# Routed experts of a mixture layer: granules of 128 rows in places of 512, 256 and 128, tokens stationary in the 128-row places, and weight loads skipped where the ring already holds the expert

## What was changed

The granule that experts are filled by is 128 rows in place of 256. The list has 12 places of 512 rows, 8 of 256 and 8 of 128: 28 places with 72 tiles, in the order of two interleaved streams, one for each half of the ring. Places whose turn has no tokens still run on padding. In a place of 128 rows the tokens are the stationary operand and the weights move, 512 columns at a time, in two halves of the hidden width; the product comes out with tokens on the partitions, so it is written to HT, transposed by TensorE through PCD, and copied to HU by ScalarE before the down product. Rows are gathered into one of two sets of buffers in place of one. Where the place two before it has the same expert, the indices of the three weight gathers are set beyond the bound, so that nothing is moved. The arithmetic on the counts is longer (five parts in place of four).

```diff
-GR = 256
-NGRAN = 2 * S // GR + NE - 1
-NPAIR = 15
-NSHORT = NGRAN - 2 * NPAIR
+
+
+
+
+GR = 128
+NLONG, NMID = 12, 8
+MID0, SHORT0 = 4 * NLONG, 4 * NLONG + 2 * NMID
+NSHORT = 2 * S // GR + NE - SHORT0
 PAD = 512
-PLACES = []
-for _i in range(NPAIR):
-    PLACES.append((2 * _i, 4))
-    if _i in (1, 3, 4, 6, 8, 9, 11, 13, 14):
-        PLACES.append((2 * NPAIR + sum(1 for _p in PLACES if _p[1] == 2), 2))
+STREAMS = ("LLLLSLLSLLLLLL", "SSSMMMMSMMMMSS")
+
+
+def _places():
+    at = {"L": 0, "M": MID0, "S": SHORT0}
+    tiles = {"L": 4, "M": 2, "S": 1}
+    pos = []
+    for stream in STREAMS:
+        pos.append([])
+        for kind in stream:
+            pos[-1].append((at[kind], tiles[kind]))
+            at[kind] += tiles[kind]
+    assert at == {"L": MID0, "M": SHORT0, "S": SHORT0 + NSHORT}
+    return [p for pair in zip(*pos) for p in pair]
+
+
+PLACES = _places()
 NPL = len(PLACES)
 TILE0 = [sum(_p[1] for _p in PLACES[:_s]) for _s in range(NPL + 1)]
 
-
-
-assert 2 * TC * BATCHES[-1][0] > NE * (2 * GR - 1)
-
-
-MC_K512, MC_EOFF, MC_REV, MC_E8, MC_GI = 0, 8, 16, 24, 32
-MC_GH, MC_GL, MC_P, MC_NH = MC_GI + NGRAN, MC_GI + 2 * NGRAN, MC_GI + 3 * NGRAN, MC_GI + 3 * NGRAN + 1
+HIDS = [2 if _p[1] == 1 else 8 for _p in PLACES]
+HID0 = [sum(HIDS[:_s]) for _s in range(NPL + 1)]
...
-            a(("hid", 4), ("meta", 0), ("hid", 5), ("hid", 6), ("meta", 1), ("hid", 7), ("down", 0),
-              ("meta", 2), ("down", 1), ("down", 2), ("meta", 3), ("down", 3))
+            a(("hid", 4), ("meta", 0), ("hid", 5), ("hid", 6), ("meta", 1), ("hid", 7), ("meta", 2),
+              ("down", 0), ("meta", 3), ("down", 1), ("meta", 4), ("down", 2), ("down", 3))
...
+    XLN2 = sbuf("XLN2", NTT * D, of=second)
     XT1 = sbuf("XT1", 8 * TC, of=second)
+    HT = sbuf("HT", D, of=second)
...
+    def row_set(s):
+
+        if s and s % 2 == 0:
+            return 1, s - 2 if s > 2 else None
+        return 0, max(s - 2, 0) if s else None
+
+    def row_slot(s, t):
+        return (XLN, XLN2)[row_set(s)[0]][:, t * D:(t + 1) * D]
+
+    def shorts(s):
+
+        return sum(1 for p in PLACES[:s] if p[1] == 1)
+
+    def ahead(s):
+
+
+        n = PLACES[s + 1][1] if s < NPL - 1 else 0
+        return range(min(2, n)), range(min(2, n), n)
...
+        def hidden_short(half, wg, wu, src):
+
+            for cols, w, signal in ((0, wg, pe_h), (512, wu, pe_u)):
+                chain(PAIR[half][:, cols:cols + 512],
+                      [(src[:, k * TC:k * TC + 128], w[:, k * D + half * 512:k * D + half * 512 + 512])
+                       for k in range(8)], signal)
...
+            short = nt == 1
+            for fm in range(HIDS[s]):
+                n = NCH * 8 + HID0[s] + fm
                 if fm < 2:
                     if s == 0:
                         pe.wait_ge(dve_add, NCH * 4 - 1 + fm)
@@ -658,11 +710,23 @@
                     pe.wait_ge(act_xtx, TILE0[s + 1])
                     pe.wait_ge(ring_in[3 * s % 6], 16 * (s // 2 + 1))
                     pe.wait_ge(ring_in[(3 * s + 1) % 6], 16 * (s // 2 + 1))
-                hidden(n, fm, RING[3 * s % 6], RING[(3 * s + 1) % 6], XT[s % 2], cols)
-                if 0 < s < NPL - 1 and fm >= 8 - PLACES[s + 1][1]:
-                    tpx(s + 1, fm - 8 + PLACES[s + 1][1])
+                if short:
+                    hidden_short(fm, RING[3 * s % 6], RING[(3 * s + 1) % 6], XT[s % 2])
+                else:
+                    hidden(n, fm, RING[3 * s % 6], RING[(3 * s + 1) % 6], XT[s % 2], n_of(s))
+                    if 0 < s < NPL - 1 and fm >= 8 - PLACES[s + 1][1]:
+                        tpx(s + 1, fm - 8 + PLACES[s + 1][1])
+            hu = NCH * 8 + HID0[s]
+            if short:
+                for t in ahead(s)[0]:
+                    tpx(s + 1, t)
+                pe.wait_ge(dve_hu, hu + 2)
+                pe.wait_ge(dve_y, TILE0[s] - 1)
+                transposes(PCD[:, 0:512], HT, pe_ht)
+                for t in ahead(s)[1]:
+                    tpx(s + 1, t)
+                pe.wait_ge(act_ht, shorts(s) + 1)
             pe.wait_ge(ring_in[(3 * s + 2) % 6], 16 * (s // 2 + 1))
-            hu = NCH * 8 + s * 8
             for tl in range(nt):
                 last = tl == nt - 1
                 acc = PB if last else (PA if tl == 1 else PCD)
@@ -670,10 +734,10 @@
                     pe.wait_ge(dve_y, TILE0[s] - 1)
                 elif tl == 2:
                     pe.wait_ge(dve_y, TILE0[s] + 1)
-                if tl == 0:
+                if tl == 0 and not short:
                     pe.wait_ge(dve_hu, hu + 7)
-                down(acc, RING[(3 * s + 2) % 6], tl, (dve_hu, hu + 8) if tl == 0 else None)
-                if s == 0:
+                down(acc, RING[(3 * s + 2) % 6], tl, (dve_hu, hu + 8) if tl == 0 and not short else None)
...
-            for fm in range(8):
-                silu(NCH * 8 + s * 8 + fm, fm, n_of(s))
-                if 0 < s < NPL - 1 and fm >= 8 - PLACES[s + 1][1]:
+            nt = PLACES[s][1]
+            for fm in range(HIDS[s]):
+                silu(NCH * 8 + HID0[s] + fm, fm, TC if nt == 1 else n_of(s))
+                if nt > 1 and 0 < s < NPL - 1 and fm >= 8 - PLACES[s + 1][1]:
                     tpx(s + 1, fm - 8 + PLACES[s + 1][1])
+            if nt == 1:
+                for t in ahead(s)[0]:
+                    tpx(s + 1, t)
+                act.wait_ge(pe_ht, shorts(s) + 1)
+                xt_copy(HU, PCD[:, 0:512], 0, act_ht)
+                for t in ahead(s)[1]:
+                    tpx(s + 1, t)
             if s == 0:
-                for t in range(NTT):
+                for t in range(PLACES[1][1]):
                     tpx(1, t)
...
+                fence(v.tensor_copy(EF[:, 0:1], F1[:, :]))
+
+                tick.up(v.memset(IN[:, 0:2], 0.0))
+                fence(v.tensor_tensor(IN[:, 2:NPL], EF[:, 2:NPL], EF[:, 0:NPL - 2], OP.is_equal))
                 p = METAC[:, MC_P:MC_P + 1]
-                tick.up(v.tensor_scalar(WIDX[:, :], EP, 128.0, p, OP.mult, OP.add))
-                tick.up(v.tensor_scalar(TI4[:, :], XP, 0.25, p, OP.mult, OP.add))
-                v.tensor_scalar(TI2[:, :], XP, 0.5, p, OP.mult, OP.add).then_inc(dve_meta, 1)
+                fence(v.tensor_scalar(EF, EF, 128.0, p, OP.mult, OP.add))
+                tick.up(v.scalar_tensor_tensor(WIDX[:, :], IN, float(NE * 128), EF, OP.mult, OP.add))
+                for nt in (4, 2):
+                    tick.up(v.tensor_scalar(TI[nt][:, :], XF, 1.0 / nt, p, OP.mult, OP.add))
+                v.tensor_scalar(TI[1][:, :], XF, 1.0, p, OP.mult, OP.add).then_inc(dve_meta, 1)
...
+        def hidden_short(n, s, half):
+            v.wait_ge(act_silu, n + 1)
+            v.wait_ge(pe_u, n + 1)
+            if half == 0:
+                v.wait_ge(pe_ht, shorts(s))
+            v.tensor_tensor(HT[:, half * 512:(half + 1) * 512], SSB[:, 0:512],
+                            PAIR[half][:, 512:1024], OP.mult).then_inc(dve_hu, 1)
...
         def rows(s):
             pool.wait_ge(tab_in[s % 3], 16 * (s // 3 + 1))
+            rs, held = row_set(s)
             for t in range(PLACES[s][1]):
-                if s:
-                    pool.wait_ge(pe_tpx, TILE0[s])
+                if held is not None:
+                    pool.wait_ge(pe_tpx, TILE0[held + 1])
 
 
                 pool.indirect_dma_start(
-                    out=xslot(t), out_offset=None, in_=xl_d[:, :],
+                    out=row_slot(s, t), out_offset=None, in_=xl_d[:, :],
                     in_offset=bass.IndirectOffsetOnAxis(
                         ap=tab(s)[:, 2 * t:2 * t + 1], axis=0),
-                    bounds_check=last_token, oob_is_err=False).then_inc(row_in[t], 16)
+                    bounds_check=last_token, oob_is_err=False).then_inc(row_in[rs][t], 16)
...
                 if kind == 2:
                     pool.wait_ge(pe_down, NCH * 4 + TILE0[before + 1])
                 else:
-                    pool.wait_ge(pe_u if kind else pe_h, NCH * 8 + before * 8 + 8)
+                    pool.wait_ge(pe_u if kind else pe_h, NCH * 8 + HID0[before + 1])
                 pool.wait_ge(ring_in[q % 6], 16 * (q // 6))
-            g = PLACES[s][0]
             pool.indirect_dma_start(
                 out=RING[q % 6][:, :], out_offset=None, in_=eb_d[kind][:, :],
                 in_offset=bass.IndirectOffsetOnAxis(
-                    ap=FIDX[:, 0:1] if s == 0 else WIDX[:, g:g + 1], axis=0)
+                    ap=FIDX[:, 0:1] if s == 0 else WIDX[:, s:s + 1], axis=0),
+                bounds_check=last_weight, oob_is_err=False
```

More of the change, by code:

```diff
@@ L79, in _host_consts @@
     e = np.arange(NE)
-    g = np.arange(NGRAN)
-    mc[:, MC_K512:MC_K512 + 8] = 2 * GR * (e + 1)
+    pos = np.array([p[0] for p in PLACES])
+    mc[:, MC_K512:MC_K512 + 8] = 4 * GR * (e + 1)
     mc[:, MC_EOFF:MC_EOFF + 8] = S * e
@@ L84, in _host_consts @@
     mc[:, MC_E8:MC_E8 + 8] = e
-    mc[:, MC_GI:MC_GI + NGRAN] = g
-    mc[:, MC_GH:MC_GH + NGRAN] = g // 2 - 1
-    mc[:, MC_GL:MC_GL + NGRAN] = g % 2
```

(154 more changed lines are left out.)

11 lines of the change are left out of this document (5 added, 6 removed).

## The program it belongs to

```python
D, E, K = 1024, 8, 2                     # width, experts, experts per token; x is (8, 4096, 1024)
xn = layernorm(x)
q, k, v = xn @ Wq.T, xn @ Wk.T, xn @ Wv.T
mem = cumsum(fft(k) * fft(v), axis=tokens)
x = x + ifft(mem * conj(fft(q))).real
xf = layernorm(x)
shared = (silu(xf @ sw_gate) * (xf @ sw_up)) @ sw_down
gate = softmax(xf @ gate_w); topw, topi = top_k(gate, 2); topw /= topw.sum()
routed = sum over the 2 chosen e of topw_e * (silu(xf @ ew_gate[e]) * (xf @ ew_up[e])) @ ew_down[e]
x = x + shared + routed
```

## Baseline

| what | value |
|---|---|
| runs of the kernel, us | 1947.4 (median of 3), 1929.48 to 1973.95 |
| profiled execution, its own time | 1945.76 us |
| span of its slowest core (core 0) | 1944.2 us, the cores 1909.9 to 1944.2 |
| PE busy, whole span | 1716.0 us (88%) |
| DVE, ACT, POOL busy | 42%, 25%, 33% |
| DMA moved | 325.35 MB, mean 167 GB/s |
| granted TensorE clock of core 0, mean | 0.949 |

### One profiled run, no edit

One profiled execution on the slowest core, in us unless ns is written; L12 is line 12 of the kernel. 1 busy time (PEld: TensorE's weight loads), 2 busy tenths in 40 slices (PEclk: granted clock), 3 DMA queues, 4 the chain that ended last, 5 costly groups with the idle time before them and its releaser, 6 DMA issues.

```text
span 1944.2 us, 26246 instructions; the slowest of 8 cores (1909.9 to 1944.2 us)
## 1 busy us (share of the span) xinstructions
PE 1716.0 (88%) x9238; PEld 852.0 (44%) x9238; DVE 821.5 (42%) x1315; ACT 493.1 (25%) x712; POOL 632.9 (33%) x660
## 2 busy tenths in 40 slices
PE   5879999989769698889859999999999998999997
PEld 2334444444324243443324554554454545454454
DVE  4558585877528457586332222221222221222222
ACT  3534242433224133242111121212111211221120
POOL 0254242423424225163322322242234213322421
PEclk9989999999889798999979999999999998999999
DMA  9999697979999999891975888778878888888886
GB/s 294 224 148 121 74 134 115 124 134 116 88 84 92 98 88 137 109 90 27 125 113 187 221 221 234 219 222 239 224 204 233 236 228 209 243 227 227 217 243 126
DMA packets 51616, 325.35 MB, mean 167 GB/s; under 512 B 11517, under 2 KB 11773, under 8 KB 38912
## 3 DMA queue, kind: packets, MB, share of 16 engines
q0 software_dynamic: 34432, 265.48, 68.8%
q1 hardware_dynamic: 17056, 58.19, 16.2%
HBM read 317.81 MB, written 117.77 MB: 224 GB/s over the span
## 4 chain that ended last, share of the span: by engine, by line
PE 54%; DMA 15%; DVE 11%; another core or an unknown queue 7%; issue 7%; POOL 3%; ACT 1%; SPq 1%; DVEq 0%; POOLq 0%; ACTq 0%
PE PB L483 20%; PE PA L483 18%; PE PCD L483 10%; DMA TAB<-t,TI 6%; DMA y<-X 4%; PE PE L483 3%; DMA xl<-XLN 3%; POOL y L1257 2%; DVE X L884 2%; DMA XLNTA<-wv 1%; PE PTR L490 1%; DVE TMPV L794 1%; DVE STATS L834 1%; DVE X L886 1%
## 5 line engine op out<-in xcount | busy, mean ns | idle before, releaser
L483 PE MATMUL PCD<-XLNTA,M 128*128 128x512 bf16 x1024 | 238.6, 387 | 21.4 <-ACT XLNTA L682 13.6
L1166 POOL DMA_INDIRECT XLN<-xl,TAB x78 | 78.4, 1005 | 544.5 <-DMA TAB<-t,TI 434.7
L1065 DVE TENSOR_TENSOR HU<-SSB,PB 128x512 bf16<-128x512 bf16 (+1 forms) x128 | 78.4, 613 | 324.5 <-PE PB L483 215.9
L729 ACT ACTIVATE SSB<-PA 128x512 bf16<-128x512 f32 (+1 forms) x128 | 68.6, 536 | 507.7 <-PE PA L483 412.1
L1065 DVE TENSOR_TENSOR HU<-SSB,PA 128x512 bf16<-128x512 bf16 (+1 forms) x128 | 78.3, 612 | 281.3 <-PE PA L483 167.5
L1134 POOL TENSOR_TENSOR RSTD<-VE,METAC 128x1 f32<-128x1 f32 x64 | 37.9, 592 | 444.9 <-DVE VE L837 444.9
L483 PE MATMUL PA<-XLNTB,RING 128*128 128x512 bf16 (+1 forms) x768 | 156.4, 357 | 11.3 <-issue 3.9
L483 PEld LDWEIGHTS PCD<-XLNTA,M 128*128 128x128 bf16 x1024 | 100.7, 100 | 143.9 <-issue 32.5
L483 PE MATMUL PB<-XLNTB,SH 128*128 128x512 bf16 x512 | 123.9, 396 | 42.6 <-DVE HU L1065 22.6
L483 PE MATMUL PB<-XLNTB,RING 128*128 128x512 bf16 (+1 forms) x768 | 156.0, 357 | 1.4 <-DVE HU L1065 0.9
L483 PE MATMUL PA<-XT,RING 128*128 128x512 bf16 (+1 forms) x768 | 139.0, 334 | 10.0 <-issue 5.4
(11 more groups left out here) (222 smaller groups left out, 2342.3 us busy)
## 6 DMA issues: line engine op xcount, KB each, us to landing
X<-x SPq DMA_DIRECT2D x32, 512.0 KB, 22.0
ebg<-ewg POOLq DMA_DIRECT2D x16, 1024.0 KB, 29.8
ebu<-ewu POOLq DMA_DIRECT2D x16, 1024.0 KB
ebd<-ewd POOLq DMA_DIRECT2D x16, 1024.0 KB
y<-X SPq DMA_DIRECT2D x32, 512.0 KB, 36.8
xl<-XLN SPq DMA_DIRECT2D x32, 256.0 KB, 9.8
X<-wq SPq DMA_DIRECT2D x4, 1024.0 KB, 12.3
SH<-wk SPq DMA_DIRECT2D x4, 1024.0 KB, 25.6
```

The lines of the kernel that those rows point to most:

```text
L483: i = pe.matmul(out, l, r, start=(k == 0), stop=(k == len(parts) - 1))
L729: act.activation(SSB[:, 0:cols], PAIR[fm % 2][:, 0:cols], AF.Silu).then_inc(act_silu, 1)
L1065: v.tensor_tensor(HU[:, fm * TC:fm * TC + cols], SSB[:, 0:cols], PAIR[fm % 2][:, 512:512 + cols], OP.mult).then_inc(dve_hu, 1)
L1166: pool.indirect_dma_start(out=xslot(t), out_offset=None, in_=xl_d[:, :], in_offset=bass.IndirectOffsetOnAxis(ap=tab(s)[:, 2 * t:2 * t + 1] ...
```

## Forecast, written ahead of the run

The kernel was taken as bound by TensorE matmul time where the change acts. 1947 - 67 (matmuls, transposes) + 20 (short places) + 5 (end) + 15 (stalls) = 1920 us; predicted 1918 us, range 1882 to 1960.

## Timing with the edit

Faster: a run takes 3.5% less time than it did.

The changed kernel takes 1874.93 us (median of 5 runs, 1860.3 to 2007.46) where the kernel before takes 1944.91 us (median of 5). The ratio is 0.965, 95% interval 0.9599 to 0.9701: about 68 us faster (58 to 78). In some executions, 2007.46 us among them, one die shows a lower granted clock; the medians of this document are over all executions, while the ratios, and the differences in us taken from them, leave those out. The profiled execution took 1860.3 us, the shortest of the five; its cores span 1825.9 to 1858.8 us, against 1909.9 to 1944.2 before, so the two traces lie further apart (85 us) than the kernels do.

The account below looks back on a forecast made before the run.

Parts of the forecast that it names:

- the supply: Weight and row loads in the expert part: DMA busy 84 to 85%, called the reserve, with fewer bytes expected to move.
- Matmul time: TensorE in the expert part: 809 us before, 747 us after; 67 us saved with granted clock and row transposes.
- The number of skips: Weight loads of the expert places: near-even routing fills two long places for most experts, giving six to eight skips.
- The detour of the short places: Before each short place's down product: VectorE, transpose and ScalarE copy add 2.5 us each, 20 us in all.
- Stalls between two short places: Where two short places follow each other, 25 us of work can't hide table wait and gathers: about 15 us.
- The tail: At the kernel's end, a short last place starts its add behind a long one's four adds: about 5 us.
- The way to the other side: Few skips and 26 us table waits in 28 rounds make GpSimd and DMA queue the bound: about 2010 us; slower 0.07.

## Review

### Why the prediction was wrong

The forecast was 1918 us (1882 to 1960), 27 us faster; it came out at 1875 us, 68 us faster by the ratio 0.965. The direction held and so did the price of the matmuls. The step that failed is the supply: the sum has no term for what the loads cost the kernel before, and so none for what the skips give back. Below, the expert part is the stretch from the first to the last matmul on the experts' weights, median of the eight cores.

**The main cause is the skipped weight loads together with the six tiles saved.** With every weight loaded the changed kernel takes 1982 us, 1.029 of the kernel before: a loss. The skips take its expert part from 962.4 to 827.2 us, 135 us. With the skips kept and six tiles put back it takes 883.2 us, so the tiles are worth 56.0 us. From before (914.6 us) to after is 87.4 us in the two traces: 31.4 us by the step to the new schedule with skips at equal tiles, and 56.0 us by fewer tiles. Neither the tile saving nor the finer granule would have shown without the skips: with 28 places of 6.29 MB all loaded, PE's waits for weights and rows grow to 143.9 us on the slowest core.

**Matmul time: near.** I took 41.4 us for a place of 512 rows, 20.9 and 10.4 us for the others, and 67 us for the six tiles with clock and transposes. Six tiles put back, as one place of 512 rows and one of 256, measured 56.0 us in the length of the expert part.

**The number of skips: wrong, 6 to 8 forecast, 16 to 19 of 28 places measured** (287.49 MB in the gathers' queue with all loads, 167.98 to 186.85 MB over the eight cores with skips, 6.29 MB a place). I counted only the long places, and of them 6 to 8 do skip. But 7 of the 8 places of 256 rows skip on every core, and 3 to 6 of the 8 places of 128 rows. The reason is argued from the program: near-even routing gives about two full blocks of 512 to each of eight experts, 16 in all, and 12 long places hold only 12. The other four spill into the eight places of 256 rows, which stand in one half of the ring behind one another; short places without tokens all take the last expert and skip as well.

**What the supply cost before: put at nothing in the sum, and the largest miss.** I called the kernel PE-bound because PE was busy 94 to 95% and charged no loss to the remaining 5 to 6%. With half of the weight loads left out of the kernel before, and no matmul changed, it is 46 us faster (ratio 0.976), and its expert part is 56 us shorter. PE's idle time falls from a median of 47.5 us to 8.6 us, and from 1110 to 1800 us the granted clock is 1.00 on all cores where it was 0.96 to 0.99; that the clock makes up the rest is argued. In the changed kernel the same relief can be read off at equal tiles: 31.4 us shorter, although the detour of its short places (below) costs 18 us, so about 49 us in all (an estimate, the sum of the two). The core I had read, core 0, showed only 8.4 us of waits named after DMA, the rest being called issue or put down to evictions. On cores 4 to 7 (die 1) the same execution says it outright, here core 4, the waits of PE:

```profile
PE PTR L490 <- DMA XLN<-xl,TAB: 45.7, 8, 20.4
PE PA L483 <- DMA RING<-ebu,WIDX: 13.8, 6, 4.1
```

**An idle gap can be paid twice.** The stretches of the kernel before, core 0, 10 us each (us, busy of PE, PEld, DVE, ACT, POOL, PEclk, DMA share, GB/s):

```profile
1600.00:1610.00 10.00, 10.00 (x84) 7.91 (x82) 2.77 (x5) 1.15 (x3) 4.64 (x5) 1.00 0.35 98
1610.00:1620.00 10.00, 5.75 (x33) 3.09 (x31) 0.42 (x1) 0.77 (x2) 8.17 (x7) 0.72 0.97 258
1620.00:1630.00 10.00, 7.78 (x56) 6.20 (x57) 1.41 (x4) 3.89 (x6) 1.40 (x2) 0.60 0.99 273
1630.00:1640.00 10.00, 10.00 (x51) 4.54 (x49) 2.84 (x3) 1.61 (x2) 0.00 (x0) 1.00 1.07 248
```

GpSimd issues seven gathers and adds, the DMA share jumps from 0.35 to 0.97, PE runs in pieces, and the granted clock falls to 0.72 and 0.60 of full, a mix of the levels of 2.4 and 1.2 GHz, before it is back at 1.00. The Trainium skill, "TensorE: Matmul & The Clock Gate", Part 1, says that the clock gate has two states and is set by how busy the engine has just been; by that rule a stall costs more than its own length, and the trace agrees: in the changed kernel (core 5) PE waited 10.2 us for rows, and from 1461 to 1472 us the granted clock was 0.50. Eight microseconds after that wait sixteen 512-column matmuls took 5.55 us, where the same view gives 3.62 us for each of the next groups, from 1475 us on, with the clock back at 1.00 (3.45 us from start to start).

```profile
1461.23 1.01 PE L533 MATMUL PTR<-IDENT,XLN 128*128 128x128 bf16 x8 [10.21 <-DMA XLN<-xl,TAB]
...
1469.31 5.55 PE L526 MATMUL PB<-RING,HU 128*128 128x512 bf16 x16 [2.19 <-ACT HU L746]
```

**The detour of the short places: the forecast 20 us was about right as a price, but the other form costs as much.** The product of a 128-row place passes VectorE, a transpose and a ScalarE copy before the down product. Waits of PE in the changed kernel, core 5:

```profile
PE PB L526 <- ACT HU L746: 9.8, 8, 2.5
PE PCD L533 <- DVE HT L1176: 2.6, 3, 1.1
```

With 5.3 us for the transposes of that product (64 matmuls) that makes 18 us. Yet with the weights stationary in those places, and no detour, the expert part is as long (829.6 against 827.2 us) and the kernel 0.9597 of before against 0.965, with intervals that overlap. So "tokens stationary" is not what makes the gain.

**Stalls between two short places, 15 us forecast:** they occur where expected. The 10.2 us wait above is the rows of the long place behind the two neighbouring short ones, after GpSimd had waited 20.5 us for the table. Over the eight cores PE's waits named after DMA sum to 10 to 44 us, median 20 us, so the size was about right too. **The tail, 5 us forecast for a last add that stands behind four others, measured nothing:** from the last matmul's end to the end of the span is 12.0 us before and after (medians of the cores). The emptier queue is not the reason, since with all weights loaded it is 11.9 us; the reason is not known.

**The way to the other side was sound but not this kernel's case.** It had few skips, GpSimd and the queue as the bound at some 36 us a round, and about 2010 us. With all weights loaded 28 rounds took 962 us, 34 us each, and the kernel 1982 us.

**What stays open.** On cores 0 to 3 the loss before showed as gaps called issue (7 to 20 us a core) and as waits put down to the evictions by VectorE and ScalarE, on cores 4 to 7 as named waits for DMA. That it comes with the load is shown, since with half of the loads it is gone on cores 0 to 3 (1.5 us of idle time) and down to 15 to 30 us on the others. How it reaches TensorE in the first case is not: the idea that instructions come late and short matmuls use them up faster predicted 2050 us or more when the long places were split into matmuls of 256 columns, and that run took 1956 us, 1.006 of the kernel before.

### What to carry to other kernels

A high busy share with the DMA at a steady 0.84 can be two bounds at once: read PE's waits on all cores, not on the slowest alone, and run the old kernel once with part of its loads left out to learn what the supply costs before pricing a change of tiling. When loads can be skipped for data that are already there, count the skips from the real distribution over every kind of place, spilled and empty ones too, because the order of the places is what makes them possible. Cutting work into smaller pieces raises the loads for each unit of compute, and it pays only with the reuse that offsets them.

### What the runs showed of the hardware

- A gather whose indices all lie beyond the bound still costs GpSimd its issue, but it lands early. The weight gathers of the changed kernel (core 5, where 18 of 28 places skip) and of the same kernel with all weights loaded (core 4); the last line of each is the time to landing over the gathers of all three matrices, moved and skipped together:

```profile
L1298 POOL DMA_INDIRECT RING<-ebu,WIDX x27: 990/996/1008, 1019.9 to 1789.3; - x27
...
DMA to landing us min/median/max: 4.4/5.4/21.7
```

```profile
L1298 POOL DMA_INDIRECT RING<-ebu,WIDX x26: 992/996/999, 1037.8 to 1925.1; - x26
...
DMA to landing us min/median/max: 8.9/16.4/27.2
```

  The Trainium skill, "Perfetto Trace Analysis", section "DMA Instruction — SWDGE (GPSIMD)", says that the profiled end of such an instruction is the end of writing descriptors, not of moving data. By that rule its duration should not change with what is moved while the descriptors stay as many, and the trace agrees: 34944 packets in the queue and 996 ns in both.
- By busy time over count, a matmul of 128 columns with its weight load beside it ran at 70 ns, one of 256 at 119 ns and one of 512 at 226 ns when a part of the weight loads was left out; in the kernel before, with all of them, the 256-column one took 133 ns. From start to start in an unbroken chain, sixteen take 1.75 us with 256 columns and 3.45 us with 512.
